# TensorE's loop written out, the fourth channel copied by VectorE, residual loads issued from ScalarE's queue

**Profiler page.** The page is one execution under the profiler, slowest core; times in us unless marked ns, Lnnn a source line. Parts: engine busy times, 40 slices in busy tenths (PEclk is TensorE's granted clock), DMA queues, the critical chain, the costliest instruction groups (busy, mean ns, idle before and its releaser), DMA issues.

```text
span 3398.6 us, 178115 instructions
## 1 busy us (share of the span) xinstructions
PE 3152.3 (93%) x82126; PEld 2668.5 (79%) x82126; DVE 1924.2 (57%) x2687; ACT 1424.8 (42%) x3618; POOL 1197.4 (35%) x525
## 2 busy tenths in 40 slices
PE   6999999999999999999899999989999999999975
PEld 6978888787888878778787888878778787887841
DVE  3246566565655656556565655656556565565665
ACT  3644444343444444444344444434444444444410
POOL 3433333333333333333333333333333333333310
PEclk9999999999999999999999999999999999999986
DMA  5379999898998989899899998989899898898988
GB/s 147 120 193 275 264 258 275 230 276 236 276 270 241 277 242 276 242 260 277 227 277 254 269 276 234 277 240 268 246 260 276 248 276 252 254 276 241 278 224 258
DMA packets 468095, 853.54 MB, mean 251 GB/s; under 512 B 41792, under 2 KB 336704, under 8 KB 467776
## 3 DMA queue, kind: packets, MB, share of 16 engines
q1 hardware_dynamic: 467840, 850.08, 87.9%
HBM read 578.85 MB, written 271.06 MB: 250 GB/s over the span
## 4 chain that ended last, share of the span: by engine, by line
PE 73%; ACT 16%; issue 6%; DMA 3%; SPq 2%; DVE 1%; ACTq 0%; DVEq 0%
PE ps_conv L579 69%; ACT Y L354 15%; PE ps_mix L579 2%; DMA out_dram<-xres 2%; PE ps_mix L598 1%; SPq L233 1%; DVE xT L426 0%; DVE zT L432 0%; ACT hi L330 0%; SPq L228 0%; DMA box_scratch<-Y 0%; DVE xres L438 0%; SPq L241 0%; DVE w L498 0%; PE ps_mix L615 0%
## 5 line engine op out<-in xcount | busy, mean ns | idle before, releaser
L301 POOL TENSOR_TENSOR lo<-xT,hi 128x1088 fp32r<-128x1088 f32 x512 | 1191.3, 2327 | 2057.8 <-ACT hi L330 2057.7
L438 DVE SCALAR_TENSOR_TENSOR xres<-ps_mix,obias,xres 128x1024 f32<-128x1024 f32 x512 | 635.2, 1280 | 1269.9 <-PE ps_mix L598 1225.0
L579 PEld LDWEIGHTS ps_conv<-hi,whi 32*128 32x128 f32 x23808 | 903.2, 189 | 339.4 <-ACT Y L354 264.8
L579 PE MATMUL ps_conv<-hi,whi 32*128 32x256 f32 x23808 | 1035.7, 298 | 91.9 <-ACT Y L354 48.3
L330 ACT ACTIVATE hi<-xT 128x1088 fp32r<-128x1088 f32 x512 | 581.9, 1137 | 1043.7 <-DVE xT L426 943.3
L579 PE MATMUL ps_conv<-hi,wlo 32*128 32x256 f32 x23808 | 914.2, 290 | 42.5 <-issue 42.5
L579 PE MATMUL ps_conv<-lo,whi 32*128 32x256 f32 x23808 | 918.4, 291 | 29.9 <-issue 29.9
L579 PEld LDWEIGHTS ps_conv<-hi,wlo 32*128 32x128 f32 x23808 | 856.2, 189 | 44.2 <-issue 44.2
L579 PEld LDWEIGHTS ps_conv<-lo,whi 32*128 32x128 f32 x23808 | 860.7, 189 | 36.9 <-issue 36.5
L354 ACT ACTIVATE Y<-ps_conv 128x512 f32<-128x512 f32 x992 | 600.1, 647 | 605.9 <-PE ps_conv L579 605.9
L426 DVE STREAM_TRANSPOSE xT<-xin 128x544 f32<-128x544 f32 x1024 | 665.7, 706 | 120.9 <-POOL lo L301 120.3
(11 more groups left out here) (62 smaller groups left out, 257.7 us busy)
## 6 DMA issues: line engine op xcount, KB each, us to landing
xin<-in_x_dram SPq DMA_DIRECT2D x256, 1024.0 KB, 5.9
xres<-in_x_dram SPq DMA_DIRECT2D x1024, 256.0 KB, 7.4
out_dram<-xres SPq DMA_DIRECT2D x1024, 256.0 KB, 5.8
boxes<-box_scratch SPq DMA_DIRECT2D x256, 160.0 KB, 6.1
box_scratch<-Y SPq DMA_DIRECT2D x1, 2560.0 KB, 14.5
Y<-in_L_conv_b_dram SPq DMA_DIRECT2D x3, 0.2 KB
Y<-in_L_conv_fc_w_dram SPq DMA_DIRECT2D x2, 1.0 KB
Y<-in_L_conv_w_dram SPq DMA_DIRECT2D x1, 12.2 KB, 2.0
```

Of the source, the lines that this page charges most:

```text
L301: nc.gpsimd.tensor_tensor(lo[:, h, :, 0:KW], xT[:, h], hi[:, h, :, 0:KW].bitcast(f32), ALU.subtract).then_inc(lo_done, 1)
L438: nc.vector.scalar_tensor_tensor(out=xres[:, b], in0=ps_mix[:, m % 2].rearrange("p t e -> p (t e)"), scalar=obias[:, 0:1], in1=xres[:, b], ...
L579: last = mm(bank(c, par, mix)[:, HALF * h:HALF * h + HALF], taps(w, c, par, r, s), windows(src, c, h, r, s), start=(k == 0), stop=(k == LAST))
```

**Old kernel.**

- median of 3 runs: 3393.13 us (3390.66 to 3394.05)
- the profiled execution's own time: 3400.43 us
- its span in the profile: 3398.6 us, granted clock 0.973
- TensorE matmuls (PE): 3152.3 us busy, 93%, 82126 matmuls
- TensorE weight loads (PEld): 2668.5 us, 79%
- VectorE (DVE): 1924.2 us, 57%
- ScalarE (ACT): 1424.8 us, 42%
- GpSimd (POOL): 1197.4 us, 35%
- DMA queue q1, data: 467840 packets, 850.08 MB, 87.9% of the 16 engines' span
- DMA queue q8, instructions: 168 packets, 2.75 MB, 0.3%
- DMA queue q14, instructions: 87 packets, 0.71 MB, 0.1%
- the chain that ended last: PE 73%, ACT 16%, issue 6%, DMA 3%, SyncE's queue 2%, DVE 1%

**Reference program.**

```python
xm = dwconv(x, w7, b7, 3) + dwconv(x, w5, b5, 2) + dwconv(x, w3, b3, 1)   # per channel
y = mean(xm, axis=(2, 3))
y = relu(y @ fc1_w.T + fc1_b)
y = sigmoid(y @ fc2_w.T + fc2_b)
x_se = xm * y[:, :, None, None]
out = einsum('nchw,oc->nohw', x_se, w1x1) + b1x1[None, :, None, None]
return out + x
```

**Modification.** VectorE copies the fourth channel of each step and sums it in an instruction of its own, counted by a new semaphore last_evac; ScalarE copies three. The two residual loads of a step are issued by ScalarE after it made the right half of hi, no longer by SyncE ahead of its stores. On TensorE the loop over pairs of steps becomes 16 steps of straight code for each image.

```diff
@@ SyncE
-            def load_res(n, m, b):
-                for l in (1, 0):
-                    a = C * (l ^ (m % 2))
-                    sp.dma_start(xres[a:a + C, b], x_fours[n, m, l]).then_inc(res_loaded[b], 16)
...
-                if mix:
-                    for m in (2 * q, 2 * q + 1):
-                        b = m % RB
-                        need(sp, out_stored[b], 32 * (USES * (n - 1) + m // RB))
-                        load_res(n - 1, m, b)
@@ ScalarE
-                for c in range(NC):
+                for c in range(NC - 1):
                     ch = NC * q + c
...
+            def load_res(n, m):
+                b = m % RB
+                need(act, out_stored[b], 32 * (USES * n + m // RB))
+                for l in (1, 0):
+                    a = C * (l ^ (m % 2))
+                    act.dma_start(xres[a:a + C, b], x_fours[n, m, l]).then_inc(res_loaded[b], 16)
...
                 if conv:
                     x_hi(t, 1)
+                if mix and q:
+                    load_res(n - 1, 2 * q)
+                    load_res(n - 1, 2 * q + 1)
...
+                if mix and q == 0:
+                    load_res(n - 1, 0)
+                    load_res(n - 1, 1)
@@ VectorE, at the end of a step
+                if conv:
+                    ch = NC * q + NC - 1
+                    dve.wait_ge(conv_done, 4 * t + 4)
+                    if mix:
+                        dve.wait_ge(tz_done, 4 * (t - NQ) + 4)
+                    src = bank(NC - 1, par, mix)
+                    nc.vector.tensor_copy(kept(ch, odd), src.rearrange("p (j k) -> p k j", k=KW)
+                                          ).then_inc(last_evac, 1)
+                    nc.vector.reduce_sum(sums[:, odd, ch:ch + 1], src, axis=mybir.AxisListType.X
+                                         ).then_inc(last_evac, 1)
@@ TensorE
-                        if k == 0 and h == 0:
-                            need(pe, evac_done, 4 * t - 3 + c if mix else 4 * t - 7 + c)
+                        if k == 0 and h == 0 and c < NC - 1:
+                            need(pe, evac_done, 3 * t - 2 + c if mix else 3 * t - 5 + c)
+                        if k == 0 and h == 0 and c == NC - 1:
+                            need(pe, last_evac, 2 * t if mix else 2 * t - 2)
...
             def image(n, odd, conv, mix):
-                if mix:
-                    first_step(n, odd, conv)
-                else:
-                    step(n, 0, 0, conv, mix)
-                    step(n, 1, 1, conv, mix)
-                    step(n, 2, 0, conv, mix)
-                with pe.Fori(0 if mix else 1, NQ // 2 - 1) as qq:
-                    step(n, 2 * qq + 1, 1, conv, mix)
-                    step(n, 2 * qq + 2, 0, conv, mix)
-                step(n, NQ - 1, 1, conv, mix)
+                for q in range(NQ):
+                    if mix and q == 0:
+                        first_step(n, odd, conv)
+                    else:
+                        step(n, q, q % 2, conv, mix)
```

More of the change, by code:

```diff
@@ L152, in conv_se_kernel @@
         evac_done = sem("evac_done")
+        last_evac = sem("last_evac")
         tz_done = sem("tz_done")
@@ L194, in more, with kept @@
             return q + ahead < NQ or not (isinstance(n, int) and n == N - 1)
+        def kept(ch, odd):
+            return bass.AP(Y, (32 if odd else 1024) * (ch // 2) + ch % 2,
+                           [[YN, P], [1024 if odd else 32, KW], [2, JW]])
         def middle(tab, size, off):
@@ L347, in evacuate @@
                     act.wait_ge(tz_done, 4 * (t - NQ) + 4)
-                for c in range(NC):
+                for c in range(NC - 1):
                     ch = NC * q + c
-                    pair, half = ch // 2, ch % 2
-                    dst = bass.AP(Y, (32 if odd else 1024) * pair + half,
-                                  [[YN, P], [1024 if odd else 32, KW], [2, JW]])
                     act.wait_ge(conv_done, 4 * t + c + 1)
-                    nc.scalar.activation(dst, bank(c, q % 2, mix).rearrange("p (j k) -> p k j", k=KW), ACT.Copy,
+                    nc.scalar.activation(kept(ch, odd), bank(c, q % 2, mix).rearrange("p (j k) -> p k j", k=KW), ACT.Copy,
                                          accum_out=sums[:, odd, ch:ch + 1]).then_inc(evac_done, 1)
+            def load_res(n, m):
[4 more added lines that the diff above has]
+                    act.dma_start(xres[a:a + C, b], x_fours[n, m, l]).then_inc(res_loaded[b], 16)
             def step(n, q, odd, conv, mix):
@@ L487, in step @@
                                             ALU.mult, ALU.add).then_inc(mean_done, 1)
-                    dve.wait_ge(evac_done, 4 * t)
+                    dve.wait_ge(evac_done, 3 * t)
+                    dve.wait_ge(last_evac, 2 * t)
                     z(0, 0)
@@ L608, in first_step @@
                     conv_slots(t, 0, True, 0, 0, 8)
-                pe.wait_ge(evac_done, 4 * t)
+                pe.wait_ge(evac_done, 3 * t)
+                pe.wait_ge(last_evac, 2 * t)
                 need(pe, out_done, mu - 1)
```

**After the run.** The changed kernel takes 3629.99 us in the median of 4 runs (3620.01 to 3635.36), against 3391.89 us of 4 runs of the kernel before: 1.07 of its time, 95% interval 1.0671 to 1.0729. The profiled execution after took 3620.01 us, that of before 3400.43 us, the longest of that kernel; differences between two traces therefore run some us larger or smaller than those of the medians.

The account below looks back on a forecast made before the run. TensorE (98% busy) and the DMA engines (96%) were taken as nearly meeting limits. Late straight code outweighs the saved wait: 240 x 0.8 = 192 us added to the kernel before, plus a little for bursts, about 3610 us, range 3300 to 3850.

Parts of the forecast that it names:

- The saved wait: Loop's steady steps on TensorE: without waiting for ScalarE's fourth copy, a step falls from 12.0 to 11.4 us.
- The product of 0.6 us and 240 steps: Worth of the saved wait alone over all steps: 240 x 0.6 = 144 us.
- the residual loads on ScalarE's queue: Loads go out later, but their adds come a step later still; ScalarE, 46% busy, can issue them; no gain priced.
- The late code: TensorE idle 2.15, 1.03 and 2.17 us in the loop's first pass: code arriving late; written out, every step pays.
- That traffic makes it late: Straight code behind crowded DMA engines: no gap at 110 GB/s, but 17 us a step instead of 12 at 286 GB/s.
- The prediction's way to the other side: Gaps come from the loop's exit jump and backlog; branchless code streams ahead, steps 11.6 to 12 us, near 3180 us; faster 0.21.
- The size of the penalty: Every written-out step: load some 240 GB/s, half of 4.6 us added, 12.0 - 0.6 + 2.3 = 13.7 us.
- the 4.6 us seen at the boundary: Late-code penalty seen in the loop's first pass, straight code at 286 GB/s; half of it was priced for every step.
- larger bursts of stores and loads that start together: Stores and residual loads now start together: a little added on top of the 192 us, reaching about 3610 us.

**Why the prediction was right.**

The change made the kernel 7% slower, 3629.99 us against a forecast of 3610 us, and the cause is the one forecast: TensorE's code, written out, arrives late behind the data on the DMA engines, and TensorE stands idle until it is there. Written out alone, with nothing else changed, it took the kernel from 3385.04 to 3793.18 us. With the loop put back into the changed kernel, it took 3241.19 us. So the straight code costs 408 us by itself and 389 us on top of the other two parts (3629.99 - 3241.19), which with the loop kept save 144 us.

**The saved wait.** Step of the prediction: without the wait for ScalarE's fourth copy a step of the loop falls from 12.0 to 11.4 us. Right: 11.42 us with the copy on VectorE and the loop kept. VectorE's copy and sum took 0.69 and 0.68 us in time that it had idle, and TensorE's waiting for the copies fell from 48.3 to 1.8 us. That idle time is only part of the saving: with the copy alone moved, TensorE's busy time fell as well, from 3152.3 to 3072.9 us. The product of 0.6 us and 240 steps gave 144 us, and 144 us is what the two parts saved, but not for that reason alone. Only about 180 of the steps ran in later passes of the loop; the copy alone saved 92 us. The other 51 us came from the residual loads on ScalarE's queue, which the prediction had priced at nothing.

**The late code.** Step of the prediction: the gaps in the loop's first pass are instruction packets that come late, and written out, every step has them. Right. In 80 us of later passes of the loop the trace shows no packet of TensorE's code; written out, 15 packets in the same 80 us. One packet of 16 KB holds the code of 128 matmuls, which TensorE runs in 128 x 32 ns = 4.1 us at the full clock. At one restart with idle DMA engines the next packet started 1.3 us behind the start of the code before it, and TensorE could go on some 2.6 us after a packet started: 3.9 us, just inside those 4.1 us. At a DMA share of 1.01 (the busy share of the 16 DMA engines) the packet started 3.6 us behind, and TensorE was idle for the rest. Over the whole trace 251 of TensorE's 279 idle stretches above 0.4 us ended 2.0 to 3.2 us after an instruction packet started. In the kernel after, idle time put down to issue comes to 333.5 us on the conv matmuls, against 92.1 us with the loop.

TensorE's busy time also grew, by 133 us (3047.8 to 3180.6 us); idle and busy together are 374 of the 388.6 us between those two traces. Part of it is the clock: after a long gap the granted clock is 0.50 (1.2 GHz) for some microseconds, and a matmul takes 56 ns instead of 32. The mean granted clock was 0.980 of 3229.6 us with the loop and 0.965 of 3618.2 us after, which is 65 and 127 us of lost time, so the clock accounts for some 62 us at the most. The rest was not separated by a run. An estimate: a matmul by itself lasts some 293 ns from start to end, where in a running row one starts every 32 ns, and 219 more gaps (273 against 54) at 0.26 us each are 57 us.

**That traffic makes it late.** With the same straight code but a quarter of the residual loads and stores (144 GB/s instead of 240), the gaps fell to 67.9 us, the kernel took 3173.34 us in its one run, and an image took 192.2 us instead of 220.0. So of the 333.5 us of gaps a fixed cost of each packet, whatever the traffic, can be 67.9 us at the most. The prediction's way to the other side, that code without a branch streams ahead and ends near 3180 us, came true only with three quarters of the residual loads and stores taken away.

The Trainium skill's page "Runtime: NRT & Kernel Launch", section "Instruction fetch mechanics", says that code comes in blocks of 16 KiB, the next one fetched while the current one runs, that the cost is mostly hidden, and that kernels prefer full unrolling where possible, since a taken branch breaks the fetching ahead. The trace agrees with the blocks (10.55 MB in 644 packets) and with one block ahead. It disagrees on the cost: with the DMA engines crowded, full unrolling cost 12% here.

**The size of the penalty.** Step of the prediction: longer steps lower the traffic to some 240 GB/s, so the penalty is half of the 4.6 us seen at the boundary, and a step takes 13.7 us. An image took 220.0 us after, 13.75 us a step, at 240 and 253 GB/s. This term was argued and not derived; that it fits this well is partly luck. In the sum two errors offset each other. The prediction took an image of the kernel before as 207 us, 12.9 us a step, and it was 204.8 us on average; so the longer steps added 15 x 15.2 = 227 us, where it had 240 x 0.8 = 192 us. And it added some 25 us for larger bursts of stores and loads that start together, which do not show: straight code cost 387.4 us in the traces without the moved loads and 388.6 us with them. As the first of these pairs also has the wait for the fourth copy, it is not excluded that a cost of the bursts and a saving cancel there.

**What to carry to other kernels.**

Before a loop on TensorE is written out, count what its code weighs against the time that it runs (here 16 KB for 4.1 us) and look at the DMA share of that stretch: at a share near 0.5 the code still came nearly in time, at 0.85 many blocks came late, and the clock falls on top. The first pass of an existing loop already shows the gaps, at a price that need not be that of every step: here about half of it came. When one change has several parts, run them apart: here a gain of 4% was hidden under a loss of 12%, and the best of these kernels with all of its work done is the one with the loop kept, 3241.19 us.

**What the runs showed of the hardware that was not expected.**

- Code has hardly any slack even at light traffic. In image 0, at a DMA share of 0.39 from 60 to 150 us, the straight kernel ran 2515 matmuls where the looped one (other parts equal) ran 2647; its seven gaps there were 0.66 to 1.69 us. One ended at 66.17 us: the packet in front of it stands at 63.75 to 64.0 us, where a burst of input data ends.
- The residual loads on a second queue saved 51 us, and 21 us of it in the traces lie in the last stretch, which only mixes (135.5 to 114.8 us). The other 30 us lie in the images before it, 2 us each, though one steady step of the loop takes 11.42 us either way. Idle time put down to issue is 13.7 us lower (105.8 to 92.1 us) and TensorE's busy time 25 us (3072.9 to 3047.8 us); why was not followed further.
- ScalarE's queue issues its loads while ScalarE still has copies ahead of it in the program. Timeline of the kernel after, rows of ScalarE, its queue and VectorE:

```profile
1512.68 0.66 ACT L346 ACTIVATE Y<-ps_conv 128x512 f32<-128x512 f32 x1 [4.02 <-PE ps_conv L599]
1512.74 0.69 DVE L530 COPY Y<-ps_conv 128x512 f32<-128x512 f32 x1 [4.52 <-PE ps_conv L599]
1512.94 0.47 ACTq L355 DMA_DIRECT2D xres<-in_x_dram  x1
...
1513.35 0.68 DVE L532 TENSOR_REDUCE sums<-ps_conv 128x1 f32<-128x512 f32 x1
1513.44 0.62 ACTq L355 DMA_DIRECT2D xres<-in_x_dram  x1
...
1514.49 1.12 ACT L325 ACTIVATE hi<-xT 128x1088 fp32r<-128x1088 f32 x1
```

The program has the loads behind the making of hi, which starts at 1514.49; the first is issued at 1512.94, during the first copy. So it is in 225 of the 240 steps: the first load is issued before the making of hi starts, 1.5 us before it in the median.
